# Own slots for sixteen x groups, no GpSimd arithmetic, and |W| read in pairs

### What is the reference?

```python
# x (16, 2048, 1024), W_fc (4096, 1024), W_proj (1024, 4096), all float32
x = x + attn(layernorm(x))      # one head, softmax over the head axis: all weights are 1,
                                # so attn adds one row per sequence: (sum of v over tokens) @ w_o.T
x = x + ffn(layernorm(x))

def ffn(x):
    h = x @ ternary(W_fc).T
    h = gelu(h)
    h = layernorm(h, ln_w, ln_b)
    return h @ ternary(W_proj).T

def ternary(W):
    gamma = mean(abs(W)) + 1e-6
    return sign(W) * minimum(round(abs(W / gamma)), 1)
```

### What does the change do?

Each of the sixteen x groups gets its own place: eight where Wv goes later, four where LT and half of Wo go, four in the ring. All loads of x, Wv, Wo and W_fc are issued by SyncE's queue; Wv waits there for the groups in its place (before, ScalarE's queue issued it). GpSimd's additions of block 0 go to VectorE, as in the other blocks. |W_fc| is read two tiles at a time, pairs 0, 8, 10, 12, 14 and tile 30 by VectorE and the rest by ScalarE; |W_proj| is read two tiles at a time by ScalarE alone (before, even tiles by VectorE, odd ones by ScalarE). QF's sign and comparison are taken for two tiles at a time.

```diff
+def scan_pairs(j):
+    if not SCAN0 <= j < SCAN1:
+        return []
     n = SCAN1 - SCAN0
-    return list(range(32 * (j - SCAN0) // n, 32 * (j - SCAN0 + 1) // n))
-def scan_on_act(t):
-    return t % 2 == 1
+    return list(range(16 * (j - SCAN0) // n, 16 * (j - SCAN0 + 1) // n))
-K_V = 11
-K_ABS = 6
+K_V = (0, 8, 10, 12, 14)
+K_ABS = 8
...
-        XR = [new(f"XR{k}", [128, D], F32, 4096) for k in range(4)]
+        XRT = new("XR", [128, 4, D], F32, 16384)
+        XR = [XRT[:, k, :] for k in range(4)]
+        XR2 = [XRT[:, 2 * k:2 * k + 2, :].rearrange("p k d -> p (k d)") for k in range(2)]
+        XS = [at(f"XS{n}", [128, D], F32, wv_at + 4096 * n) for n in range(8)]
+        XS += [at(f"XS{8 + n}", [128, D], F32, lt_at + 4096 * n) for n in range(4)] + XR
...
@@ sync
             for n in range(16):
-                if n >= 4:
-                    sync.wait_ge(p_sv, n - 3)
-                sync.dma_start(out=XR[n % 4][:], in_=xg[XO[n], :, :]).then_inc(d_ring[n % 4], 16)
+                if n < 12:
+                    sync.dma_start(out=XS[n][:], in_=xg[XO[n], :, :]).then_inc(d_x[n], 16)
+                else:
+                    sync.dma_start(out=XS[n][:], in_=xg[XO[n], :, :]).then_inc(d_ring[n - 12], 16)
+            for k in range(4):
+                sync.wait_ge(p_sv, 2 * k + 2)
+                sync.dma_start(out=WV[:, 2 * k:2 * k + 2, :],
+                               in_=wvg[2 * k:2 * k + 2].rearrange("c p d -> p c d")).then_inc(d_wv[k], 16)
             for k in range(4):
                 WO, h = (WO0, k) if k < 2 else (WO1, k - 2)
+                if k < 2:
+                    sync.wait_ge(p_sv, 2 * k + 10)
...
@@ gpsimd
-            for j in range(NJ):
-                gpsimd.wait_ge(a_gelu, j + 1)
...
-                    gpsimd.tensor_tensor(out=S1[:], in0=S1[:], in1=GT[j % 2][:], op=OP.add).then_inc(g_s1, 1)
...
-                    gpsimd.tensor_tensor(out=S2[:], in0=S2[:], in1=GSQ[:], op=OP.add).then_inc(g_s2, 1)
...
@@ scalar, |W_fc|
+                if k < 15:
+                    scalar.activation(out=PB[:].rearrange("p (j d) -> p j d", j=2), in_=WF[:, 2 * k:2 * k + 2, :],
+                                      func=AF.Abs, accum_out=pscan[:, k:k + 1]).then_inc(a_scf, 1)
...
@@ scalar, block loop
-                    if b == 0 and j + LA < NJ:
-                        sign_f(j + LA)
+                    if b == 0 and j % 2 == 0 and j + LA < NJ:
+                        sign_f(j + LA, 2)
...
-                        if c < 34:
-                            scalar.wait_ge(g_s1, min(c - 1, 32))
...
-                    if 1 <= c <= NJ:
-                        scalar.wait_ge(g_s2, c)
-                    elif c > NJ:
-                        scalar.wait_ge(v_s2, c - NJ)
+                    if c >= 1:
+                        scalar.wait_ge(v_s2, c)
...
+                        for k in scan_pairs(j):
+                            for t in (2 * k, 2 * k + 1):
+                                s, v = landed(4 + t)
+                                scalar.wait_ge(s, v)
+                            if k >= 1:
+                                scalar.wait_ge(a_scp, k)
+                            scalar.activation(out=PB[:], in_=XR2[k % 2], func=AF.Abs,
+                                              accum_out=pscan[:, k:k + 1]).then_inc(a_scp, 1)
...
@@ vector
+            def abs_f(k):
+                vector.wait_ge(d_wf[k], 16)
+                vector.tensor_reduce(out=pscan[:, k:k + 1], in_=WF[:, 2 * k:2 * k + 2, :].rearrange("p j d -> p (j d)"),
+                                     axis=AX, op=OP.add, apply_absolute_value=True)
...
-                    if b == 0 and j + LA < NJ:
-                        quant_f(j + LA)
-                    if b >= 1:
-                        vector.wait_ge(a_sq, c + 1)
...
+                    if b == 0 and j % 2 == 0 and j + LA < NJ:
+                        quant_f(j + LA, 2)
+                    vector.wait_ge(a_sq, c + 1)
...
-                            vector.tensor_reduce(out=pscan[:, t:t + 1], in_=XR[(16 + t) % 4][:], axis=AX, op=OP.add,
-                                                 apply_absolute_value=True).then_inc(v_scp, 1)
```

More of the change, by code:

```diff
@@ L30 @@
 SCAN0, SCAN1 = 1, 26
-def scan_tiles(j):
+def scan_pairs(j):
     if not SCAN0 <= j < SCAN1:
@@ L93, in build_nc @@
         WV = at("WV", [128, 8, D], F32, wv_at)
-        wo_at = top[0]
+        lt_at = top[0]
         LT = new("LT", [128, 2, 8, 512], F16, 16384)
-        WO0 = at("WO0", [128, 4, D], F32, wo_at)
-        XR = [new(f"XR{k}", [128, D], F32, 4096) for k in range(4)]
+        WO0 = at("WO0", [128, 4, D], F32, lt_at)
+        XRT = new("XR", [128, 4, D], F32, 16384)
[3 more added lines that the diff above has]
+        XS += [at(f"XS{8 + n}", [128, D], F32, lt_at + 4096 * n) for n in range(4)] + XR
         ATT0 = new("ATT0", [128, D], F32, 4096)
@@ L140, in build_nc @@
         d_ring = [sem(f"d_ring{k}") for k in range(4)]
+        d_x = [sem(f"d_x{k}") for k in range(12)]
         d_wv = [sem(f"d_wv{k}") for k in range(4)]
@@ L150, in build_nc @@
         v_gf = sem("v_gf"); v_tf = sem("v_tf"); v_qf = sem("v_qf")
-        v_scp = sem("v_scp"); v_gp = sem("v_gp"); v_tp = sem("v_tp"); v_qp = sem("v_qp")
+        v_gp = sem("v_gp"); v_tp = sem("v_tp"); v_qp = sem("v_qp")
         v_hi = sem("v_hi"); v_s2 = sem("v_s2"); v_g = sem("v_g"); v_ev = sem("v_ev"); v_i16 = sem("v_i16")
@@ L160, in build_nc @@
         a_ev = sem("a_ev")
-        g_s1 = sem("g_s1"); g_s2 = sem("g_s2")
         p_tr = sem("p_tr"); p_mx = sem("p_mx"); p_sv = sem("p_sv"); p_vb = sem("p_vb"); p_ab = sem("p_ab")
@@ L173, in build_nc @@
                 ring += [("wa", n) for n in range(16)]
-        at_ring = {what: 80 + m for m, what in enumerate(ring)}
+        at_ring = {what: 68 + m for m, what in enumerate(ring)}
         def landed(r):
@@ L212, in transposes @@
                                              in_=HL(gr)[:, s, :]).then_inc(d_tr[gr % 2], 16)
-            def scanned(q):
-                sync.wait_ge(a_scp if scan_on_act(q) else v_scp, q // 2 + 1)
             for t in range(32):
@@ L220, in _ @@
                 else:
-                    scanned(t - 4)
-                r = 16 + t
+                    sync.wait_ge(a_scp, (t - 4) // 2 + 1)
+                r = 4 + t
                 sync.dma_start(out=XR[r % 4][:], in_=wpg[t, :, :]).then_inc(d_ring[r % 4], 16)
@@ L225, in _ @@
                 if u < 4:
-                    scanned(28 + u)
+                    sync.wait_ge(a_scp, 15 + u // 2)
                 else:
                     sync.wait_ge(v_qp, u - 3)
-                r = 48 + u
+                r = 36 + u
                 sync.dma_start(out=XR[r % 4][:], in_=wpg[u, :, :]).then_inc(d_ring[r % 4], 16)
@@ L244, in load @@
                     src = wvg[n, :, :] if n < 8 else wog[n - 8, :, :]
-                r = 80 + m
+                r = 68 + m
                 sync.dma_start(out=XR[r % 4][:], in_=src).then_inc(d_ring[r % 4], 16)
@@ L297, in _, with sign_f @@
         def _(scalar):
-            def sign_f(j):
+            def sign_f(j, n=1):
                 if j == 0:
                     scalar.wait_ge(v_tf, 1)
-                scalar.activation(out=QF[:, j, :], in_=WF[:, j, :], func=AF.Sign, saturate=False,
-                                  bias=tf).then_inc(a_sf, 1)
+                scalar.activation(out=QF[:, j:j + n, :], in_=WF[:, j:j + n, :], func=AF.Sign, saturate=False,
+                                  bias=tf).then_inc(a_sf, n)
             def sign_p(u):
-                s, v = landed(48 + u)
+                s, v = landed(36 + u)
                 scalar.wait_ge(s, v)
@@ L308, in sign_p @@
                     scalar.wait_ge(v_tp, 1)
-                scalar.activation(out=QP[:, u, :], in_=XR[(48 + u) % 4][:], func=AF.Sign, saturate=False,
+                scalar.activation(out=QP[:, u, :], in_=XR[(36 + u) % 4][:], func=AF.Sign, saturate=False,
                                   bias=tp).then_inc(a_sp, 1)
@@ L327, in abs_f @@
             def abs_f(k):
+                if k in K_V:
+                    return
+                n = k - sum(v < k for v in K_V)
                 scalar.wait_ge(d_wf[k], 16)
[L329 to L336, removed]
+                if n >= 1:
+                    scalar.wait_ge(a_scf, n)
+                if k < 15:
+                    scalar.activation(out=PB[:].rearrange("p (j d) -> p j d", j=2), in_=WF[:, 2 * k:2 * k + 2, :],
+                                      func=AF.Abs, accum_out=pscan[:, k:k + 1]).then_inc(a_scf, 1)
+                else:
+                    scalar.activation(out=P[0], in_=WF[:, 31, :], func=AF.Abs,
+                                      accum_out=pscan[:, 16:17]).then_inc(a_scf, 1)
             def hi_0(g):
@@ L341, in hi_0 @@
                     scalar.wait_ge(p_tr, 4 * (g - 2) + 4)
-                scalar.activation(out=HL(g)[:, 0, :], in_=XR[XO.index(g) % 4][:], func=AF.Copy).then_inc(a_hi, 1)
```

(62 more changed lines are left out.)

### Where does the old version spend its time?

One profiled execution on the slowest core, in us unless ns is written; L12 is line 12 of the kernel. 1 busy time (PEld: TensorE's weight loads), 2 busy tenths in 40 slices (PEclk: granted clock), 3 DMA queues, 4 the chain that ended last, 5 costly groups with the idle time before them and its releaser, 6 DMA issues.

```text
span 2003.3 us, 23819 instructions; the slowest of 8 cores (1990.5 to 2003.3 us)
## 1 busy us (share of the span) xinstructions
PE 1877.0 (94%) x8626; PEld 862.8 (43%) x8626; DVE 1139.3 (57%) x1662; ACT 511.5 (26%) x763; POOL 138.9 (7%) x133
## 2 busy tenths in 40 slices
PE   4429879999999999999999999999999999999998
PEld 2213334444444444444444444444444444444443
DVE  4579996557767677537740677137730676147421
ACT  0266655113322332013310332013210332023200
POOL 0006670000000000000000000000000000000000
PEclk8759989999999999999999999999999999999999
DMA  5962438520054002610041003210040003100010
GB/s 177 322 216 100 153 104 283 139 85 1 0 147 161 29 1 55 239 43 1 0 113 35 22 1 63 72 35 1 1 127 30 13 1 64 43 22 1 0 43 21
DMA packets 93556, 148.44 MB, mean 74 GB/s; under 512 B 63104, under 2 KB 63232, under 8 KB 91392
## 3 DMA queue, kind: packets, MB, share of 16 engines
q1 hardware_dynamic: 83120, 109.17, 18.2%
q0 software_dynamic: 9232, 33.56, 4.7%
q10 hardware_dynamic: 1088, 4.19, 0.7%
HBM read 115.44 MB, written 16.78 MB: 66 GB/s over the span
## 4 chain that ended last, share of the span: by engine, by line
PE 88%; DVE 5%; issue 3%; DMA 1%; DVEq 1%; ACT 1%; POOL 0%; SPq 0%; ACTq 0%; POOLq 0%
PE FB L527 40%; PE PB L604 39%; PE PB L548 3%; DVE G L895 2%; PE PB L573 1%; PE FB L548 1%; PE FB L468 1%; DMA XR<-x 1%; DVE small L903 1%; PE FB L452 1%; DVE G L881 1%; PE FB L564 1%; PE FB L442 1%; ACT GT L389 0%; POOL S L276 0%
## 5 line engine op out<-in xcount | busy, mean ns | idle before, releaser
L527 PE MATMUL FB<-LT,QF 128*128 128x512 f16 x4096 | 896.1, 382 | 19.4 <-DVE QF L695 19.2
L604 PE MATMUL PB<-QP,G 128*128 128x512 fp8e4 x3584 | 776.1, 379 | 0.0
L527 PEld LDWEIGHTS FB<-LT,QF 128*128 128x128 fp8e4 x4096 | 402.0, 98 | 511.6 <-issue 36.3
L604 PEld LDWEIGHTS PB<-QP,G 128*128 128x128 f16 x3584 | 350.5, 98 | 421.6 <-issue 0.6
L389 ACT ACTIVATE GT<-FB 128x512 f32<-128x512 f32 x256 | 152.7, 597 | 997.8 <-PE FB L527 532.8
L881 DVE TENSOR_SCALAR G<-GT,lnw_c 128x512 f16<-128x512 f32 x256 | 135.2, 528 | 194.9 <-ACT GT L389 194.8
L755 DVE SCALAR_TENSOR_TENSOR XE<-PB,small,XE 128x1024 f32<-128x1024 f32 x28 | 35.9, 1284 | 347.9 <-PE PB L604 346.4
L895 DVE SCALAR_TENSOR_TENSOR G<-GT,lnw_c,G 128x512 f16<-128x512 f32 x256 | 211.4, 826 | 0.4
L892 DVE TENSOR_TENSOR S<-S,GT 128x512 f32<-128x512 f32 x217 | 150.2, 692 | 51.9 <-ACT GSQ L396 51.9
L396 ACT ACTIVATE GSQ<-GT 128x512 f32<-128x512 f32 x256 | 161.2, 630 | 29.0 <-POOL S L276 5.5
L893 DVE TENSOR_TENSOR S<-S,GSQ 128x512 f32<-128x512 f32 x217 | 148.5, 684 | 0.0
(11 more groups left out here) (134 smaller groups left out, 756.5 us busy)
## 6 DMA issues: line engine op xcount, KB each, us to landing
XR<-wp SPq DMA_DIRECT2D x64, 512.0 KB, 4.4
XR<-x SPq DMA_DIRECT2D x60, 512.0 KB, 5.3
WF<-wf SPq DMA_DIRECT2D x16, 1024.0 KB, 29.8
XE<-x POOLq DMA_DIRECT2D x32, 512.0 KB, 3.8
out<-XE POOLq DMA_DIRECT2D x31, 512.0 KB, 2.9
WV<-wv ACTq DMA_DIRECT2D x4, 1024.0 KB, 6.6
WO<-wo SPq DMA_DIRECT2D x4, 1024.0 KB, 13.1
XR<-wv SPq DMA_DIRECT2D x8, 512.0 KB, 7.0
```

The lines of the kernel that those rows point to most:

```text
L527: last = tensor.matmul(out=F[j % 4], lhsT=QF[:, j, 128 * d:128 * d + 128], rhs=LT[:, s, d, :], start=(d == 0 and s == 0), stop=(d == 7 and ...
L604: last = tensor.matmul(out=P[tg % 2][:, 512 * hh:512 * hh + 512], lhsT=G[:, j, s, 128 * tg:128 * tg + 128], rhs=QP[:, j, 512 * hh:512 * hh ...
```

### How fast was the old version?

| | us |
|---|---|
| median of 3 runs | 2001.81 |
| lowest, highest | 2001.27, 2004.2 |
| profiled execution | 2004.88 |
| its span, slowest core (core 6) | 2003.3 |
| spans of the eight cores | 1990.5 to 2003.3 |

### Faster or slower?

Run time went down by 2.4%.

| | before | after |
|---|---|---|
| median (runs) | 2002.07 us (4) | 1978.57 us (4) |
| lowest | 2001.27 us | 1954.82 us |
| profiled execution | 2004.88 us | 1955.22 us |
| its span, slowest core | 2003.3 us (core 6) | 1953.7 us (core 7) |
| spans of the eight cores | 1990.5 to 2003.3 us | 1950.5 to 1953.7 us |

The ratio is 0.9763, with a 95% interval of 0.974 to 0.9787: about 47 us faster. The median of after is no guide: two of its four runs had a die at a lower granted clock (2001.91 and 2046.1 us), so the ratio rests on the other two, of 1954.82 and 1955.22 us.

The account below looks back on a forecast made before the run. It took waiting for x to bound the stage before block 0, VectorE block 0, and TensorE the seven later blocks. Sum: 2001.8 - 30 (earlier start) - 4 (block 0) = 1967 us, range 1953 to 1980.

Parts of the forecast that it names:

- x ends at about 50 us, 24 us earlier: Before block 0: with a place for each x group, TensorE takes 1.94 us a group and ends sixteen near 50 us.
- Block 0 starts near 117 us: Stage before block 0: its first matmul comes near 117 us instead of 147.5, a gain of 30 us.
- The |W_fc| scan ends the stage as forecast: Before block 0: |W_fc| ends with about 10 us of VectorE work, four 2.3 us pairs and one tile.
- VectorE's operations are long because GpSimd adds: Block 0: VectorE operations take 1277 against about 760 ns, first quantisations 1871 against 1290, while GpSimd adds.
- Block 0 gains 4 us: Block 0: 18 us gained on VectorE, 16 us returned, GpSimd's last additions off the end; 4 us counted.
- eight waits of VectorE for GELU: Block 0, ScalarE: a |W_proj| scan and sign pair ahead of the next GELU lose about 2 us, eight times: 16 us.
- Both VectorE terms: Block 0: a pair of tiles costs VectorE about 8.9 us before and 7.6 us after; 14 pairs give 18 us.
- The way to end slower: Operations not long because of GpSimd, early stage held by something else: 25 us more, 2027 us; chance of slower 0.03.

### Why was the prediction right on the whole, and which terms were mis-sized?

The main cause of the outcome is the early start of block 0: on the slowest core it began 29.0 us earlier, 118.58 instead of 147.53 us, and 24.8 of that came from x having places of its own. With x back in its four slots and Wv on its old queue, and everything else changed, the kernel took 1980.9 us instead of 1955.0: 26 us lost again. The second cause is that GpSimd no longer adds while VectorE works. Moving those additions alone, in the kernel before, took 1986.9 us, 15 us less; giving them back to GpSimd in the changed kernel cost 9 us. Put in a row, these kernels lead from before to after: 2002.1 us, 1986.9 with the additions moved, 1980.9 with the pairs and the new scans as well, 1955.0 with x in its own places as well. So the pairs and the scans together are worth about 6 us; how these divide was not run.

- **x ends at about 50 us, 24 us earlier.** Right: 48.8 us. The step was to take the cost of a group where TensorE wasn't starved (1.82 us and a gap) and to see that the load, not the matmul, set the pace. The ring's loads waited for TensorE to free a slot; with a place for each group the trace shows fourteen groups in a row, one every 1.94 us.
- **Block 0 starts near 117 us.** Right: 118.58. The |W_fc| scan ends the stage as forecast, on VectorE, four pairs in 8.85 us and one tile in 1.21.
- **VectorE's operations are long because GpSimd adds.** Right, and tested from both sides. With the additions back on GpSimd in the changed kernel, VectorE had 1.2 us less to do for each tile and block 0 still took 6.1 us more, because its other operations grew: the first part of G from 483 to 1315 ns, the second from 745 to 1552, a QF pair from 2346 to 3152. With the additions moved to VectorE and nothing else, each fell to its short length (the second part of G from 1277 to 751 ns). In the kernel before, an operation in the middle of block 0 either pays about 1 us or nothing (0.48 or 1.45 us, 0.74 or 1.75, 1.27 or 2.28); the reductions, with 1.21 us, never pay. The Trainium skill's page "SBUF — State Buffer", section "Who interferes with whom", says that GpSimd shares a port pair with VectorE as an exclusive lock, for which VectorE's operations contend when they have two SBUF inputs and GpSimd reads SBUF, or when they run in a two-port mode, and on this chip a reduction never. This trace agrees, with those lengths.
- **Block 0 gains 4 us.** Wrong in size, and this is why the time came out at 1955 and not at the predicted 1967 us, near the lower end of the range of 1953 to 1980 (the sum itself gives 1967.8): block 0 gained 17.4 us, and 3.3 more came after it. The forecast was 18 us from VectorE for 14 pairs of tiles, less 16 us returned by eight waits of VectorE for GELU, and a little for the end. The eight waits were there, at the tiles forecast, and each cost 1.9 us (a pair of tiles took 9.1 us with one and 7.2 without), so that term was right at 15 us. Both VectorE terms were mis-sized. A pair before was put at 8.9 us; the trace has 120.6 us from the third tile to the 29th, 9.3 a pair. A pair after was put at 7.6 us by adding durations; in the trace neighbours overlap by some 0.08 us (a start every 0.60 us for an addition of 0.68), and the pair takes 7.2, of which 0.3 is a short wait for GELU. The two make 0.8 us for each of 13 pairs, 10 us. The start of the block and its end, where the last tiles no longer met GpSimd's additions, gave 5.6 us. The 3.3 us after the block are GpSimd's too: that stretch fell from 1705.0 to 1701.6 us with the additions alone moved, and with them back on GpSimd it was 1705.0 again.
- **What the eight waits are worth.** As a cost they were right; taking them away gave less. With the sign pairs moved out of the way of the scans, nothing else changed, the kernel took 1944.4 us, 10.6 less, not 15. TensorE then ran 77 us unbroken; it had been just behind VectorE.
- **The way to end slower** is out. It held that the operations are long for another reason, so that VectorE takes over GpSimd's additions and gets nothing back (2027 us); the additions alone made the kernel 15 us faster.

### What carries over to other kernels?

Where one operation shows two lengths in the order of time, look for an engine that it shares something with before counting its work; work on the second engine isn't free, and taking it back can shorten the first. A small ring of slots costs what its loads wait for: where a stage has dead space that is needed only later, let every tile have its own place. When pieces are merged into longer ones on an in-order engine, check what comes to stand together ahead of the operation that others wait for; and size a busy engine by the spacing of starts, not by the sum of durations.

### What did the runs show of the hardware that was not expected?

In the kernel before and with x in the ring, cores 4 and 5, and with the additions alone cores 6 and 7, had in block 0 a granted clock of 0.81 over 40 us, neither of the two levels (1.2 and 2.4 GHz are 0.50 and 1.00), while TensorE was busy all the time. Core 5 with x in the ring, and core 6 of the same run (columns as above), each in a stretch early in block 0:

```profile
170.00:210.00 40.00, 40.00 (x154) 16.53 (x152) 31.10 (x43) 31.46 (x36) 0.00 (x0) 0.81 0.48 163
```

```profile
150.00:190.00 40.00, 40.00 (x187) 18.11 (x186) 34.27 (x46) 32.10 (x38) 0.00 (x0) 1.00 0.46 136
```

TensorE is busy all the time in both, with 154 matmuls in one and 187 in the other. Where TensorE is close to being the limit this costs time: with x in the ring, block 0 lasted 135.8 and 136.5 us on these two cores and 132.8 to 133.1 on the others. In the kernel before, where VectorE was the limit, cores 4 and 5 lost nothing: block 0 took them 146.5 and 146.6 us, the others 149.0 to 150.9.

In the trace after the change all cores had 1.00 from 140 to 180 us. They also end within 3.2 us of each other instead of 12.8, but that isn't the clock's doing: cores 4 and 5 weren't the last before, and most of the spread was there at the last matmul over x already (64.7 to 73.8 us, now 46.5 to 48.8). Why these cores had 0.81, and whether the earlier start took it away, wasn't tried.
